# One graph stage, written in another order on four engines: gather, linear layers, maximum and head sums one pair later

## The chip, the cores and the metric

The kernel runs on one core of one Trainium2 chip. The metric is the device time of a whole run in microseconds (us). All engines of the core work at once and meet only at semaphores: TensorE (PE), VectorE (DVE), ScalarE (ACT), GpSimd (POOL) and SyncE (SP), which issues the transfers.

## What is computed

The reference is one graph attention layer with a residual, and one feed-forward layer with a choice of experts. 32 graphs of 256 nodes with 128 features pass through both. The change is in the first part of the graph layer, whose core is:

```python
x0 = _layernorm(x)                                  # 32 graphs, 256 nodes, 128 features
Xq = (x0 @ W_lin.T).reshape(bt, n, h, dh)           # 4 heads of 32
Xv = (x0 @ W_val.T).reshape(bt, n, h, dh)
e = einsum('behd,hd->beh', leaky_relu(Xq[:, src] + Xq[:, dst], 0.2), a)   # 256 edges
e = e + log(A0[src, dst] + EPS)
attn = softmax of e over the edges of one source node
Y = segment_sum(attn[..., None] * Xv[:, dst], src)
x = x + Y @ W_out.T
...
x = x + ffn(_layernorm(x))                          # routing, two experts of eight, layer norm
```

## The kernel before, in words

The 32 graphs are worked on as 16 pairs (`NP`). In the first stage pair n goes through these steps, each on the engine named:

1. VectorE: `statistics` (4 `bn_stats` into `stats`) and `means` (4 `bn_aggr` into `mean_var`).
2. GpSimd: `layer_norm_shift` gives `minus_mean`, `var_eps`, `rstd` (a power) and `shift`, all of 128x4.
3. The normed pair `z`, 128x512: VectorE writes its first half (`normed`, two `tensor_scalar` of 128x128, L288), ScalarE the second (two `activation`, L428).
4. ScalarE rounds `z` to `z_hi` (L434). VectorE takes the rest, `z_lo` = `z` - `z_hi` (L605). The two together keep the precision of float32 in the cheaper matmul type.
5. TensorE: the gather, 8 matmuls of 512 columns, `z_hi` and `z_lo` against the table `gather`, into two PSUM banks. It picks for each edge the sum of source and target node, and the target node.
6. ScalarE copies the result to `gathered` (128x1024, L438).
7. TensorE: the linear layers, 4 matmuls with W_lin and 4 with W_val (the trace shows each float32 matmul as two).
8. ScalarE: `q_low` = 0.2 q (L443) and the copy `v_sb` (L445).
9. VectorE: the maximum of q and `q_low` is the leaky ReLU, `act_q` (L610).
10. GpSimd multiplies it by `a` (`times_a`, L268, written to `weighed`, which shares the tile `u`). VectorE does it for the last pair.
11. VectorE sums each head (L622, into `raw_logits`, which shares the tile `attn`).

After the 16 pairs the attention softmax runs over all graphs at once, then the second graph stage, routing and the feed-forward stage.

There is no scheduler. Each engine runs its own program in the order written. `turns` calls `turn(i, r)` for i = 0, 1, 2, ...: the first turns and the last ones are written out, and those between are a hardware loop of two turns a pass. Inside a turn `live(i - k)` means "pair i - k, if there is one", so k is how many turns behind the newest pair a step works. The buffers `z`, `z_hi`, `z_lo`, `stats`, `gathered`, `q_low`, `act_q` and the PSUM banks exist twice, for even and odd pairs. Where an order needs it, an engine waits for another's semaphore, as in `pe.wait_ge(z_lo_ready, n + 1)`.

SyncE loads `x` in 8 chunks of two pairs each. VectorE waits for chunk 0 before turn 0, for chunk 1 in turn 2, and for the other six between turns 3 and 4:

```python
            for n in range(2, XCH):
                dve.wait_ge(x_in[n], 16)
            turns(dve, 6, turn, 4)
```

Between turns 3 and 4 VectorE also picks the edge weights from the adjacency matrix (`adj_pick`, `adj_edge`, `same`). TensorE runs idle matmuls (`stay_warm`) where it would wait long.

## Time and profile before

| | |
|---|---|
| time of the three runs shown | 287.34 us median, 285.16 lowest, 287.62 highest |
| profiled execution, first to last instruction (its span) | 284.2 us |
| profiled execution, whole | not listed apart; the fastest run is 1.0 us above the span |
| TensorE clock granted, mean | 0.977 of full |
| first stage, first gather to last linear layer | 16.6 to 78.2 us |
| of it the stretch in a steady rhythm | 34 to 66 us |

The profile gives, for one execution, each engine's instructions with start and duration, the idle time in front of an instruction and what ended it, and the clock that TensorE was granted. A duration in the trace is a little longer than the distance to the next instruction of the same engine where they follow without a wait, because they overlap. So the length of a turn is read from starts, not from durations. All times count from the start of the span.

### The profile page before, as it was taken

Reading aid. Unit: us, or ns where it says so; the run is one execution under the profiler, and the core shown is the slowest. Engines: PE = TensorE matmul, PEld = TensorE weight load, DVE = VectorE, ACT = ScalarE, POOL = GpSimd, SP = SyncE. Lnnn points to the kernel's source line nnn. Section 1 sums busy time; section 2 is a strip of 40 time slices with the busy share of each in tenths; the row PEclk is TensorE's granted clock in tenths of the full one; section 3 lists DMA queues with packets and bytes.
Section 4 is the critical chain, followed back from the end, with each engine's and each line's share of the span. In section 5 each row is a group of like instructions: output and inputs, shape, how many; then the busy total and the mean of one; then the engine's idle time right before and its main releaser. Section 6 shows DMA issues by size and latency. Waiting matters only on the chain.

```text
span 284.2 us, 5960 instructions
## 1 busy us (share of the span) xinstructions
PE 260.0 (91%) x1555; PEld 230.3 (81%) x1555; DVE 237.0 (83%) x818; ACT 185.0 (65%) x429; POOL 142.8 (50%) x230
## 2 busy tenths in 40 slices
PE   5899999999984899999988799999999999999970
PEld 3788888888872799999966599999989898989850
DVE  3988999999688389999874525689999999999985
ACT  1259898888722115757785779988878787878400
POOL 2376776767546025654660605455555555555421
PEclk9999999999998699999999889999999999999997
DMA  5993000000000000000000000011111111111122
GB/s 152 356 365 130 0 0 0 0 0 1 1 2 0 1 0 2 0 0 0 0 0 3 0 1 2 0 37 38 37 37 37 37 37 37 37 37 37 43 68 74
DMA packets 10092, 11.43 MB, mean 40 GB/s; under 512 B 856, under 2 KB 9696, under 8 KB 9824
## 3 DMA queue, kind: packets, MB, share of 16 engines
q1 hardware_dynamic: 10080, 11.29, 11.8%
q8 instruction: 5, 0.08, 0.1%
q14 instruction: 7, 0.06, 0.1%
HBM read 7.10 MB, written 4.19 MB: 40 GB/s over the span
## 4 chain that ended last, share of the span: by engine, by line
PE 49%; DVE 31%; issue 8%; POOL 4%; DVEq 3%; ACT 3%; DMA 1%; POOLq 0%; SPq 0%; ACTq 0%
PE psum L867 43%; DVE z L288 5%; DVE stats L276 5%; PE psum L1006 3%; DVE x_sb L817 2%; DVE mean_var L282 2%; DVE q_low L857 2%; POOL rstd L254 2%; PE psum L957 2%; DVE act_q L610 2%; DVE gathered L838 1%; DVE attn L622 1%; DVE yT L827 1%; DMA edges_col_i<-in_edges_col 1%; DVE attn L682 1%
## 5 line engine op out<-in xcount | busy, mean ns | idle before, releaser
L523 ACT ACTIVATE hT<-psum,b_sel 128x256 f32<-128x256 f32 x128 | 50.6, 488 | 22.1 <-PE psum L867 21.6
L867 PE MATMUL psum<-hT,gathered 128*128 128x256 f32 x256 | 60.3, 379 | 0.0
L867 PE MATMUL psum<-z_hi,w_sel 128*128 128x256 f32 x256 | 57.7, 310 | 0.1
L254 POOL TENSOR_TENSOR rstd<-var_eps,minus_half 128x4 f32<-128x4 f32 x48 | 49.8, 1037 | 3.8
L867 PEld LDWEIGHTS psum<-hT,gathered 128*128 128x128 f32 x256 | 46.3, 190 | 5.0
L867 PEld LDWEIGHTS psum<-z_hi,w_sel 128*128 128x128 f32 x256 | 42.9, 195 | 1.1 <-issue 0.3
L838 DVE TENSOR_SCALAR gathered<-w_sb,weight_bc 128x256 f32 x64 | 36.8, 633 | 1.4 <-DVE b_mix L804 0.8
L502 ACT CAST w_sel<-w_parts 128x512 fp32r x64 | 37.1, 649 | 0.4 <-issue 0.4
L867 PE MATMUL psum<-z_lo,w_sel 128*128 128x256 f32 x128 | 36.8, 288 | 0.0
L252 POOL TENSOR_TENSOR var_eps<-mean_var,ln_eps 128x4 f32<-128x4 f32 x48 | 9.7, 201 | 48.3 <-DVE mean_var L282 48.3
L867 PE MATMUL psum<-spread,av 128*128 128x256 f32 x128 | 31.8, 395 | 1.3 <-DVE av L714 1.3
L867 PE MATMUL psum<-count_row,ones 128*128 128x256 f32 x114 | 30.1, 413 | 2.3 <-POOL ln_eps L341 2.3
L867 PEld LDWEIGHTS psum<-nets_sb,gathered 128*128 128x128 f32 x256 | 30.9, 191 | 1.4
L402 POOL TENSOR_TENSOR z_lo<-v_sb,z_hi 128x512 fp32r<-128x512 f32 x16 | 20.9, 1304 | 22.0 <-ACT z_hi L496 22.0
L867 PE MATMUL psum<-nets_sb,gathered 128*128 128x128 f32 x256 | 31.0, 275 | 0.0
L260 POOL TENSOR_TENSOR minus_mean<-mean_var,minus_one 128x4 f32<-128x4 f32 x32 | 6.7, 210 | 47.3 <-DVE mean_var L282 45.4
L461 ACT COPY yT<-psum 128x512 f32<-128x512 f32 x16 | 9.4, 587 | 29.5 <-PE psum L867 29.5
L867 PEld LDWEIGHTS psum<-spread,av 128*128 128x128 f32 x128 | 24.4, 200 | 4.7 <-issue 1.7
L867 PE MATMUL psum<-gather,z_hi 128*128 128x512 f32 x64 | 26.9, 420 | 0.5 <-DVE z_lo L605 0.2
L276 DVE BATCH_NORM_STATS2 stats<-x_sb 128x6 f32 (+1 forms) x128 | 27.2, 273 | 0.0
L867 PEld LDWEIGHTS psum<-count_row,ones 128*128 128x128 f32 x114 | 22.5, 207 | 5.4 <-POOL ln_eps L341 2.3
L867 PEld LDWEIGHTS psum<-z_lo,w_sel 128*128 128x128 f32 x128 | 24.9, 195 | 0.7
(138 smaller groups left out, 487.7 us busy)
## 6 DMA issues: line engine op xcount, KB each, us to landing
x_sb<-in_x SPq DMA_DIRECT2D x8, 512.0 KB, 8.7
out_y<-x_sb SPq DMA_DIRECT2D x16, 256.0 KB, 2.1
hT<-in_w SPq DMA_DIRECT2D x1, 1024.0 KB, 7.0
w_sb<-in_w SPq DMA_DIRECT2D x1, 1024.0 KB, 9.0
adj_sb<-in_adj SPq DMA_DIRECT2D x1, 256.0 KB, 5.7
nets_sb<-in_nets SPq DMA_DIRECT2D x1, 192.0 KB, 3.8
edges_row_i<-in_edges_row SPq DMA_DIRECT2D x1, 128.0 KB, 2.6
a_sb<-in_a_row SPq DMA_DIRECT2D x1, 64.0 KB, 5.5
```

The costliest lines, as they stand in the source:

```text
L252: nc.gpsimd.tensor_tensor(cut(var_eps, s, T), var, ln_eps[:, :], ALU.add).then_inc(var_eps_ready, 1)
L254: nc.gpsimd.tensor_tensor(cut(rstd, s, T), cut(var_eps, s, T), minus_half[:, :], ALU.pow).then_inc(scale_ready, 1)
L260: nc.gpsimd.tensor_tensor(cut(minus_mean, s, T), mean, minus_one[:, :], ALU.mult)
L276: last = nc.vector.bn_stats(cut(stats, s, T * 6, t * 6, 6), src[:, t * D:(t + 1) * D])
L288: last = nc.vector.tensor_scalar(dst[:, t * D:(t + 1) * D], src[:, t * D:(t + 1) * D], cut(mean_var, s, 2 * T, 2 * t, 1), cut(rstd, s, T, ...
L402: nc.gpsimd.tensor_tensor(cut(uT_lo, r, G * N), cut(uT_sb, i, G * N), cut(uT_hi, r, G * N).bitcast(f32), ALU.subtract).then_inc(uT_lo_read ...
L461: nc.scalar.copy(cut(yT, s, G * N), banks[s]).then_inc(y_copied, 1)
L502: last = nc.scalar.copy(cut(w1_sel, (s * G + g) * TOP + k, 2 * EW) .rearrange("p (h e) -> p h e", h=2), chosen)
L523: last = nc.scalar.activation(cut(hT, ((s * G + g) * TOP + k) * FC + c, N), banks[2 * g + k][:, c * N:(c + 1) * N], ACT.Gelu, bias=b1_sel[ ...
L838: last = nc.vector.tensor_scalar(cut(w2_sel, r * G * TOP + m, FC * D), w2_sb[:, bass.ds(offsets[m], EW)], cut(weight_bc, i, G * 2 * TOP, g ...
L867: return nc.tensor.matmul(out_, lhsT, rhs, start=start, stop=stop)
L1006: last = nc.tensor.transpose(banks[6 + s][:, t * P:(t + 1) * P], cut(sT, s * T + t, P), ident[:])
```

## The change

Only the order of the first graph stage and the lags in it change; no operation is added or removed. With i the turn:

| engine | order within a turn before (pair) | order now (pair) |
|---|---|---|
| VectorE | z (i-2), means (i-1), statistics (i), z_lo (i-2), maximum (i-5), head sums (i-6) | maximum (i-6), head sums (i-7), means (i-1), statistics (i), z_lo (i-3), z (i-2) |
| ScalarE | z, z_hi (i-2), gathered (i-3), q_low, v (i-4) | q_low, v (i-5), gathered (i-4), z, z_hi (i-2) |
| GpSimd | scale and shift (i-1), times a (i-5) | times a (i-6), scale and shift (i-1) |
| TensorE | gather (i-2), linear layers (i-3) | gather (i-3), linear layers (i-4) |

Two waits are added: GpSimd's `minus_mean` waits for `z_act_ready` of two pairs before, and VectorE's means wait for `z_dve_ready` of two pairs before. On TensorE the order of the matmuls stays; only where its loop begins moves.

```diff
--- before.py
+++ after.py
@@ -222,9 +222,9 @@
             return not isinstance(n, int) or 0 <= n < NP
-        def turns(eng, lag, turn, first=0):
-
-            head = max(lag + lag % 2, 2)
+        def turns(eng, lag, turn, first=0, head=2):
+
+            head = max(lag + lag % 2, head)
             for i in range(first, head):
                 turn(i, i % 2)
             with eng.Fori(head // 2, NP // 2) as j:
@@ -349,14 +349,16 @@
             pool.wait_ge(nets_in, 32)
             def turn(i, r):
+                if live(i - 6) and not (isinstance(i, int) and i - 6 == NP - 1):
+                    n, s = i - 6, r
+                    pool.wait_ge(leaky_ready, n + 1)
+                    times_a(nc.gpsimd, n, s, weighed_ready)
                 if live(i - 1):
                     n, s = i - 1, (r + 1) % 2
+                    if not isinstance(n, int) or n >= 2:
+                        pool.wait_ge(z_act_ready, n - 1)
                     pool.wait_ge(means_ready, n + 1)
                     layer_norm_shift(pool, n, s, 0, shift1_ready)
-                if live(i - 5) and not (isinstance(i, int) and i - 5 == NP - 1):
-                    n, s = i - 5, (r + 1) % 2
-                    pool.wait_ge(leaky_ready, n + 1)
-                    times_a(nc.gpsimd, n, s, weighed_ready)
             turn(0, 0)
             turn(1, 1)
             turn(2, 0)
@@ -366,7 +368,7 @@
                 nc.gpsimd.tensor_scalar(cut(target_hot, k, N), count_row[:], sorted_col[:, 2 * k + 1:2 * k + 2],
                                         None, ALU.is_equal).then_inc(hots_ready, 1)
             turn(3, 1)
-            turns(pool, 5, turn, 4)
+            turns(pool, 6, turn, 4)
             pool.wait_ge(same_ready, 1)
@@ -421,6 +423,17 @@
             def turn(i, r):
+                if live(i - 5):
+                    n, s = i - 5, (r + 1) % 2
+                    act.wait_ge(q_ready, n + 1)
+                    nc.scalar.mul(cut(q_low, s, G * E), banks[4 + s], SLOPE).then_inc(q_low_ready, 1)
+                    act.wait_ge(v_ready, n + 1)
+                    nc.scalar.copy(cut(v_sb, n, G * K * D), banks[6 + s]).then_inc(v_copied, 1)
+                if live(i - 4):
+                    n, s = i - 4, r
+                    act.wait_ge(gather_ready, n + 1)
+                    nc.scalar.copy(cut(gathered, s, G * 2 * E), psum[:, 2 * s * 512:(2 * s + G) * 512]
+                                   ).then_inc(gathered_copied, 1)
                 if live(i - 2):
                     n, s = i - 2, r
                     act.wait_ge(shift1_ready, n + 1)
@@ -432,18 +445,7 @@
                     act.wait_ge(z_act_ready, n + 1)
                     act.wait_ge(z_dve_ready, n + 1)
                     nc.scalar.copy(cut(z_hi, s, T * D), cut(z, s, T * D)).then_inc(z_hi_ready, 1)
-                if live(i - 3):
-                    n, s = i - 3, (r + 1) % 2
-                    act.wait_ge(gather_ready, n + 1)
-                    nc.scalar.copy(cut(gathered, s, G * 2 * E), psum[:, 2 * s * 512:(2 * s + G) * 512]
-                                   ).then_inc(gathered_copied, 1)
-                if live(i - 4):
-                    n, s = i - 4, r
-                    act.wait_ge(q_ready, n + 1)
-                    nc.scalar.mul(cut(q_low, s, G * E), banks[4 + s], SLOPE).then_inc(q_low_ready, 1)
-                    act.wait_ge(v_ready, n + 1)
-                    nc.scalar.copy(cut(v_sb, n, G * K * D), banks[6 + s]).then_inc(v_copied, 1)
-            turns(act, 4, turn)
+            turns(act, 5, turn)
             act.wait_ge(adj_picked, 2)
@@ -581,40 +583,21 @@
             def turn(i, r):
                 if isinstance(i, int) and i in (0, 2):
                     dve.wait_ge(x_in[i // 2], 16)
-                if live(i - 1):
-                    dve.wait_ge(stats_ready, i)
-                if live(i - 2):
-                    n, s = i - 2, r
-                    dve.wait_ge(scale_ready, n + 1)
-                    normed(cut(z, s, T * D), cut(x_sb, n, T * D), s, range(C), z_dve_ready)
-                if live(i - 1):
-                    means((r + 1) % 2)
-                if live(i):
-                    statistics(cut(x_sb, i, T * D), r)
-                if isinstance(i, int) and i == 2:
-
-                    dve.wait_ge(sorted_copied, 1)
-                    for c in range(C):
-                        chain(nc.vector.tensor_scalar(cut(source_of, c, E), cut(sorted_row, 0, E),
-                                                      node_col[:, c:c + 1], None, ALU.is_equal),
-                              prep_steps, prep, False)
-                    assert prep[0] == PREP_SOURCE
-                if live(i - 2):
-                    n, s = i - 2, r
-                    dve.wait_ge(z_hi_ready, n + 1)
-                    nc.vector.tensor_tensor(cut(z_lo, s, T * D), cut(z, s, T * D),
-                                            cut(z_hi, s, T * D).bitcast(f32), ALU.subtract).then_inc(z_lo_ready, 1)
-                if live(i - 5):
-                    n, s = i - 5, (r + 1) % 2
+                if live(i - 6):
+                    n, s = i - 6, r
                     dve.wait_ge(q_low_ready, n + 1)
                     nc.vector.tensor_tensor(cut(act_q, s, G * E), banks[4 + s], cut(q_low, s, G * E),
                                             ALU.max).then_inc(leaky_ready, 1)
-                if isinstance(i, int) and i == NP + 4:
+                if isinstance(i, int) and i == NP + 5:
                     dve.wait_ge(leaky_ready, NP)
                     times_a(nc.vector, NP - 1, (NP - 1) % 2, last_weighed_ready)
-                if live(i - 6):
-                    n, s = i - 6, r
+                if live(i - 1):
+                    dve.wait_ge(stats_ready, i)
+                    if not isinstance(i, int) or i >= 3:
+                        dve.wait_ge(z_dve_ready, i - 2)
+                if live(i - 7):
+                    n, s = i - 7, (r + 1) % 2
                     if isinstance(n, int) and n == NP - 1:
                         dve.wait_ge(last_weighed_ready, 1)
                     else:
@@ -622,6 +605,27 @@
                     nc.vector.tensor_reduce(cut(raw_logits, n, G * K * H),
                                             cut(weighed, s, G * K * D).rearrange("p (m d) -> p m d", d=DH),
                                             AX.X, ALU.add).then_inc(logits_ready, 1)
+                if live(i - 1):
+                    means((r + 1) % 2)
+                if live(i):
+                    statistics(cut(x_sb, i, T * D), r)
+                if live(i - 3):
+                    n, s = i - 3, (r + 1) % 2
+                    dve.wait_ge(z_hi_ready, n + 1)
+                    nc.vector.tensor_tensor(cut(z_lo, s, T * D), cut(z, s, T * D),
+                                            cut(z_hi, s, T * D).bitcast(f32), ALU.subtract).then_inc(z_lo_ready, 1)
+                if live(i - 2):
+                    n, s = i - 2, r
+                    dve.wait_ge(scale_ready, n + 1)
+                    normed(cut(z, s, T * D), cut(x_sb, n, T * D), s, range(C), z_dve_ready)
+                if isinstance(i, int) and i == 2:
+
+                    dve.wait_ge(sorted_copied, 1)
+                    for c in range(C):
+                        chain(nc.vector.tensor_scalar(cut(source_of, c, E), cut(sorted_row, 0, E),
+                                                      node_col[:, c:c + 1], None, ALU.is_equal),
+                              prep_steps, prep, False)
+                    assert prep[0] == PREP_SOURCE
             for i in range(2):
                 turn(i, i)
@@ -650,7 +654,7 @@
                                     ALU.is_equal).then_inc(same_ready, 1)
             for n in range(2, XCH):
                 dve.wait_ge(x_in[n], 16)
-            turns(dve, 6, turn, 4)
+            turns(dve, 7, turn, 4)
             sm = [0]
@@ -898,8 +902,8 @@
             def turn(i, r):
-                if live(i - 2):
-                    n, s = i - 2, r
+                if live(i - 3):
+                    n, s = i - 3, (r + 1) % 2
                     pe.wait_ge(z_lo_ready, n + 1)
                     for g in range(G):
                         for c in range(C):
@@ -908,8 +912,8 @@
                                           cut(gather, c, 2 * E),
                                           c == 0 and part is z_hi, c == C - 1 and part is z_lo)
                     last.then_inc(gather_ready, 1)
-                if live(i - 3):
-                    n, s = i - 3, (r + 1) % 2
+                if live(i - 4):
+                    n, s = i - 4, r
                     pe.wait_ge(gathered_copied, n + 1)
                     if not isinstance(n, int) or n >= 2:
                         pe.wait_ge(leaky_ready, n - 1)
@@ -927,7 +931,7 @@
             for i in range(4):
                 turn(i, i % 2)
             pe.wait_ge(adj_picked, 1)
-            turns(pe, 3, turn, 4)
+            turns(pe, 4, turn, 4, head=6)
             pe.wait_ge(ident_set, 2)
```

Where an order matters it is shown as each engine's own list of instructions, before and now. The names are tiles; `psum` stands for any bank.

ScalarE at the end of the stage, before: the last turn that has everything (z of pair 15, gather copy of pair 14, q_low and v of pair 13), then the two turns that drain it:

```order
L428 ACTIVATE z<-x_sb,shift,rstd 128x128 x2
L434 CAST z_hi<-z 128x512
L438 COPY gathered<-psum 128x1024
L443 ACTIVATE q_low<-psum 128x512
L445 COPY v_sb<-psum 128x512
L438 COPY gathered<-psum 128x1024
L443 ACTIVATE q_low<-psum 128x512
L445 COPY v_sb<-psum 128x512
L443 ACTIVATE q_low<-psum 128x512
L445 COPY v_sb<-psum 128x512
```

The same place now (q_low and v of pair 12, gather copy of pair 13, z of pair 15, and the drain as far as q_low of pair 15):

```order
L429 ACTIVATE q_low<-psum 128x512
L431 COPY v_sb<-psum 128x512
L435 COPY gathered<-psum 128x1024
L441 ACTIVATE z<-x_sb,shift,rstd 128x128 x2
L447 CAST z_hi<-z 128x512
L429 ACTIVATE q_low<-psum 128x512
L431 COPY v_sb<-psum 128x512
L435 COPY gathered<-psum 128x1024
L429 ACTIVATE q_low<-psum 128x512
L431 COPY v_sb<-psum 128x512
L435 COPY gathered<-psum 128x1024
L429 ACTIVATE q_low<-psum 128x512
```

The copy of a pair's gather, and with it `z` and `z_hi` of a later pair, moved from ahead of the copy of `v_sb` to behind it.

VectorE between turns 3 and 4, before, with what each instruction waits for:

```order
L282 BN_AGGR mean_var<-stats 128x2 x4
L276 BN_STATS stats<-x_sb 128x6 x4
L605 TENSOR_TENSOR z_lo<-z,z_hi 128x512 [waits z_hi_ready]
L644 TENSOR_TENSOR av<-psum,av 128x512 [waits adj_rows_ready,hots_ready]
L646 TENSOR_REDUCE adj_edge<-av 128x2 [waits adj_picked]
L649 TENSOR_TENSOR same<-sorted_row 128x255
L288 TENSOR_SCALAR z<-x_sb,mean_var,rstd 128x128 [waits x_in6,x_in7,x_in5,stats_ready,x_in4,scale_ready,x_in3,x_in2]
```

The same place now:

```order
L648 TENSOR_TENSOR av<-psum,av 128x512 [waits adj_rows_ready,hots_ready]
L650 TENSOR_REDUCE adj_edge<-av 128x2 [waits adj_picked]
L653 TENSOR_TENSOR same<-sorted_row 128x255
L282 BN_AGGR mean_var<-stats 128x2 [waits x_in6,x_in7,x_in5,stats_ready,x_in4,z_dve_ready,x_in3,x_in2]
L282 BN_AGGR mean_var<-stats 128x2 x3
L276 BN_STATS stats<-x_sb 128x6 x4
L615 TENSOR_TENSOR z_lo<-z,z_hi 128x512 [waits z_hi_ready]
```

The `z_lo` of pair 1 moved from ahead of the wait for the last six chunks of `x` to behind it, with a set of means and of statistics in between.

VectorE in one turn, before (the first turn behind the loop, which has no statistics left):

```order
L288 TENSOR_SCALAR z<-x_sb,mean_var,rstd 128x128 x2
L282 BN_AGGR mean_var<-stats 128x2 x4
L605 TENSOR_TENSOR z_lo<-z,z_hi 128x512
L610 TENSOR_TENSOR act_q<-psum,q_low 128x512
L622 TENSOR_REDUCE attn<-u 128x16
```

One turn now (turn 7, ahead of the loop):

```order
L589 TENSOR_TENSOR act_q<-psum,q_low 128x512
L605 TENSOR_REDUCE attn<-u 128x16
L282 BN_AGGR mean_var<-stats 128x2 x4
L276 BN_STATS stats<-x_sb 128x6 x4
L615 TENSOR_TENSOR z_lo<-z,z_hi 128x512
L288 TENSOR_SCALAR z<-x_sb,mean_var,rstd 128x128 x2
```

`z` moved from shortly behind the maximum, whose result starts GpSimd's multiplication, to the end of the turn.

## Rows read from the trace of the kernel before

**Rows 1.** Busy time of the engines, from the page: us, share of span, instructions.

```profile
PE 260.0 (91%) x1555; PEld 230.3 (81%) x1555; DVE 237.0 (83%) x818; ACT 185.0 (65%) x429; POOL 142.8 (50%) x230
```

**Rows 2.** Table of stretches: length, each engine's busy us, TensorE clock, DMA share, GB/s.

```profile
27.00:66.00 39.00, 38.78 (x243) 33.63 (x242) 39.00 (x130) 33.31 (x62) 28.34 (x51) 1.00 0.00 0
```

**Rows 3.** Timeline of VectorE: start us, duration us, instruction; one early row, one steady turn.

```profile
22.09 0.61 DVE L288 TENSOR_SCALAR z<-x_sb,mean_var,rstd 128x128 f32<-128x128 f32 x2
...
40.22 0.67 DVE L605 TENSOR_TENSOR z_lo<-z,z_hi 128x512 fp32r<-128x512 f32 x1
...
42.01 1.19 DVE L288 TENSOR_SCALAR z<-x_sb,mean_var,rstd 128x128 f32 x2
43.12 0.36 DVE L282 BATCH_NORM_AGGREGATE mean_var<-stats 128x2 f32<-128x6 f32 x4
43.41 0.83 DVE L276 BATCH_NORM_STATS2 stats<-x_sb 128x6 f32 x4
44.17 0.67 DVE L605 TENSOR_TENSOR z_lo<-z,z_hi 128x512 fp32r<-128x512 f32 x1
```

**Rows 4.** Timeline of GpSimd, the same turn, and one late row.

```profile
40.06 1.01 POOL L254 TENSOR_TENSOR rstd<-var_eps,minus_half 128x4 f32<-128x4 f32 x1
...
41.57 1.29 POOL L268 TENSOR_TENSOR u<-act_q,a_sb 128x512 f32<-128x512 f32 x1 [0.22 <-DVE act_q L610]
...
67.69 1.50 POOL L254 TENSOR_TENSOR rstd<-var_eps,minus_half 128x4 f32<-128x4 f32 x1
```

**Rows 5.** Timeline of TensorE, early turns: first gather matmul, linear layers, next gather.

```profile
22.21 0.48 PE L867 MATMUL psum<-gather,z_hi 128*128 128x512 f32 x1
...
24.16 1.95 PE L867 MATMUL psum<-nets_sb,gathered 128*128 128x128 f32 x16
25.86 0.48 PE L867 MATMUL psum<-gather,z_hi 128*128 128x512 f32 x1
```

**Rows 6.** Timeline of VectorE where it waits for the last chunks of x.

```profile
19.57 0.60 DVE L288 TENSOR_SCALAR z<-x_sb,mean_var,rstd 128x128 f32<-128x128 f32 x2 [0.66 <-DMA x_sb<-in_x]
```

**Rows 7.** Timeline of TensorE: last matmul of gather 0, first of gather 1.

```profile
18.41 0.39 PE L867 MATMUL psum<-gather,z_lo 128*128 128x512 f32 x1
18.64 0.40 PE L867 MATMUL psum<-gather,z_hi 128*128 128x512 f32 x1
```

**Rows 8.** Timeline of ScalarE in a turn in which it waited for TensorE.

```profile
26.23 0.59 ACT L445 COPY v_sb<-psum 128x512 f32 x1 [0.22 <-PE psum L867]
26.71 0.88 ACT L428 ACTIVATE z<-x_sb,shift,rstd 128x128 f32 x2
27.62 0.62 ACT L434 CAST z_hi<-z 128x512 fp32r<-128x512 f32 x1
```

**Rows 9.** Timeline of ScalarE at the end of the stage.

```profile
71.14 0.62 ACT L434 CAST z_hi<-z 128x512 fp32r<-128x512 f32 x1 [0.75 <-DVE z L288]
...
74.70 1.01 ACT L438 COPY gathered<-psum 128x1024 f32<-128x1024 f32 x1 [1.06 <-PE psum L867]
75.61 0.60 ACT L443 ACTIVATE q_low<-psum 128x512 f32<-128x512 f32 x1
76.49 0.59 ACT L445 COPY v_sb<-psum 128x512 f32<-128x512 f32 x1 [0.27 <-PE psum L867]
```

**Rows 10.** Timeline of VectorE, the last z_lo.

```profile
71.78 0.69 DVE L605 TENSOR_TENSOR z_lo<-z,z_hi 128x512 fp32r<-128x512 f32 x1 [0.74 <-ACT z_hi L434]
```

**Rows 11.** Timeline of TensorE: last gather begins, linear layers of pairs 14 and 15.

```profile
72.53 0.50 PE L867 MATMUL psum<-gather,z_hi 128*128 128x512 f32 x1 [0.24 <-DVE z_lo L605]
...
74.51 3.73 PE L867 MATMUL psum<-nets_sb,gathered 128*128 128x128 f32 x32
```

**Rows 12.** Timeline of TensorE: what it did behind two of its waits.

```profile
7.91 1.22 PE L867 MATMUL psum<-placed,ones_r 128*128 128x512 f32 x2 [1.86 <-DVE placed L570]
...
91.62 0.69 PE L942 MATMUL psum<-ident,attn 128*128 128x128 f32 x2 [3.91 <-DVE attn L682]
```

**Rows 13.** Table of stretches, after the second of these waits; the clock is third from the end.

```profile
93.64:97.00 3.36, 3.36 (x8) 2.73 (x9) 0.45 (x1) 0.00 (x0) 0.00 (x0) 0.50 0.01 2
```

24 lines of the change are left out of this document (12 added, 12 removed).

## The prediction, made before the changed kernel ran

> **What bounds the kernel now.** I read the page first. TensorE is busy for 91% of the span and VectorE for 83% [rows 1], but that mixes stages, and only the first one is rewritten. So the table of stretches comes next, for 27 to 66 us: TensorE has 38.78 us of work records in 39.00 us and VectorE has 39.00 [rows 2]. Both look full, and only the order of their instructions tells which sets the pace.
>
> On VectorE's timeline the same step comes back after 44.17 - 40.22 = 3.95 us, and no row of that turn has idle time in front [rows 3]. Sixteen pairs, one per turn. TensorE can go faster: in the early turns it takes 24.16 - 22.21 = 1.95 us for the gather and 25.86 - 24.16 = 1.70 us for the linear layers, 3.65 us a pair with no idle time [rows 5]. So VectorE sets the pace in the steady part, TensorE in the first turns.
>
> Why VectorE needs 3.95 us is seen in one instruction group. The two halves of `z` take 0.61 us in the early row and 1.19 us in the steady turn [rows 3]. In the steady turn GpSimd's multiplication (L268) runs from 41.57 to 42.86 us [rows 4], and `z` starts at 42.01 within it and ends at 43.20. VectorE stood still beside GpSimd for 1.19 - 0.61 = 0.58 us. Without it a turn would be 3.95 - 0.58 = 3.37 us.
>
> **The change, part by part.**
>
> *The stall of z.* In the new order `z` comes last in the turn, behind maximum, head sums, means, statistics and `z_lo`. The multiplication starts 0.75 us or so after the maximum does and lasts 1.29 us [rows 4]; `z` now starts 3.37 - 0.52 = 2.85 us after the maximum. So the 0.58 us go, VectorE falls to 3.37 us a turn, and it is no longer what paces the stage. What is late next is the question. TensorE's 3.65 is a floor.
>
> *A longer loop through ScalarE.* ScalarE now copies `v_sb` of pair k before it touches the gather of pair k+1, and only then makes `z` and `z_hi` of pair k+3. That gives a ring: linear layers k, copy of v k, copy of gather k+1, `z` and `z_hi` k+3, `z_lo` k+3, gather k+3, linear layers k+2. Its links, all from starts:
> - linear layers to copy of v: 26.23 - 24.16 = 2.07 [rows 5, 8]
> - that copy to the next instruction: 26.71 - 26.23 = 0.48 [rows 8]
> - copy of the gather to the next: 75.61 - 74.70 = 0.91 [rows 9]
> - ScalarE's half of `z` to `z_hi`: 27.62 - 26.71 = 0.91 [rows 8]
> - `z_hi` to `z_lo`: 71.78 - 71.14 = 0.64 [rows 9, 10]
> - `z_lo` to the gather: 72.53 - 71.78 = 0.75 [rows 10, 11]
> - gather to linear layers: 74.51 - 72.53 = 1.98 [rows 11]
>
> The sum is 7.74 us, and it leads from pair k to k+2, so 3.87 us a pair. That is above TensorE's 3.65 and above VectorE's 3.37. Before, `z_hi` stood ahead of both copies and this ring did not exist. So of the 0.30 us that a turn could gain (3.95 to 3.65) some 0.08 are left. From gather 1 to gather 15 the ring is passed seven times: 7 x 7.74 = 54.2 us. Before it was 72.53 - 18.64 = 53.9 us [rows 7, 11], since the early turns already ran at 3.65. **Sum of the middle: +0.3 us.** VectorE has 0.5 us of slack a turn under this pace; that covers the added wait for `z_dve_ready`, which is for an instruction of the turn before.
>
> *The start.* Gather 1 needs `z_lo` of pair 1. Before, that stood ahead of the wait for the last six chunks of `x`, and gather 1 followed gather 0 at once at 18.64 [rows 7]. Now it stands behind. The wait ended at 19.57, after 0.66 us of idle time that a transfer ended [rows 6], and the transfers are the same in both kernels. Behind it come means, 43.41 - 43.12 = 0.29, statistics, 44.17 - 43.41 = 0.76 [rows 3], then `z_lo` to gather, 0.75: 19.57 + 1.80 = 21.37. The linear layers of pair 0 stand behind gather 1 on TensorE, so nothing fills the gap. Gather 0 itself still follows the adjacency product, since `z_lo` of pair 0 comes only about 1 us later than before and that slack was there (an estimate from the same links). **Start: 21.37 - 18.64 = +2.7 us.** GpSimd's early turns and the one more written-out turn of TensorE lie beside this wait and cost nothing; without it they would have cost some tenths at most.
>
> *The end.* Once no gather is left, TensorE's next work is the linear layers of pair 15, and they need the copy of gather 15. Before, ScalarE made that copy while TensorE did pair 14, and 14 and 15 ran back to back in 3.73 us [rows 11]. Now the copy waits for v of pair 14: 76.49 - 74.51 = 1.98 until that copy starts [rows 9, 11], 0.48 to the next instruction, 1.01 for the gather copy [rows 9] and 0.06 to TensorE, 3.53, then 1.95 for pair 15 [rows 5], 5.48 together. **End: 5.48 - 3.73 = +1.75 us.** Maximum, multiplication and head sums behind pair 15 keep their order on VectorE, so the softmax starts as much later.
>
> *GpSimd.* Its turn is 1.25 for the multiplication and 1.7 for the four small ones, 2.9 in 3.87. The new wait for `z_act_ready` is met by then: ScalarE's `z` ends before the multiplication does. But the small instructions now run beside `z_lo` and `z`. What that costs is not in the trace as such; the nearest rows bound it. When `rstd` started first (40.06), `z_lo` at 40.22 took its usual 0.67 us [rows 3, 4]: nothing for VectorE. When `z_lo` starts first, `rstd` takes 1.50 instead of 1.01 us [rows 4]: 0.49 for GpSimd, which fits its slack of 0.9. I take nothing, the nearest row; the upper end is the collision below. The Trainium skill, SBUF — State Buffer, section Who interferes with whom, says that a VectorE instruction with two SBUF inputs and a GpSimd instruction that reads SBUF exclude each other for the whole of the earlier one. By that rule `z_lo` at 40.22 should have stood until 41.07, and the trace shows that it did not; for the multiplication beside `z` the trace agrees (0.58 us lost).
>
> **The sum:** 0.3 + 2.7 + 1.75 = +4.8 us on a span of 284.2, so 289.0. The profiled run is on the short side: the fastest run is 285.16, the median 287.34. On the median it gives 292.1; the later stages only start later. About 1%, 2.9 us, is what a measurement of this kernel can tell from no change.
>
> **The rivals.**
>
> *The clock falls in the gap (33%).* TensorE's last work of gather 0 starts at 18.41 and ends at 18.80 [rows 7], and it would idle until 21.37, 2.6 us. A wait of 1.86 us left the clock at full; in that of 3.91 us it fell to half [rows 12], 1.2 GHz, and was still there for 3.36 us of steady matmuls [rows 13]. 2.6 lies between. If it falls, 3.36 us at half speed lose 1.7 us, and the ring does not give them back: 293.8. Against: most rows nearby keep the full clock, and transfers and VectorE make no difference to it.
>
> *TensorE's own pace (12%).* If the ring is shorter than its links, since some overlap, the middle runs at 3.65: 14 x 3.65 = 51.1, a gain of 2.8 against 53.9. With start and end, +1.7: 289.0. For it: 7.74 is only 0.44 above 2 x 3.65.
>
> *Collision (5%).* `rstd` now starts about 3.5 us after `z_lo` and would still run for 0.7 us when the next `z_lo` is due. If it holds VectorE off all that time, each of seven passes of the ring gains 0.7: +4.9 more, 297. The rule of the Trainium skill above, SBUF — State Buffer, Who interferes with whom, would have it so. Rows 3 and 4 speak against it.
>
> *VectorE's stall is all there is (3%), the other side.* The place is the steady turn, the price 0.58 us of it. If neither ring nor TensorE held the stage, 14 turns of 3.37 are 47.2 us, 6.7 less than before; with start and end -2.2 us, 285.1. It decides from a turn of (53.9 - 4.45) / 14 = 3.53 us on, and TensorE has not gone below 3.65 in any row. That is why I hardly believe it.
>
> **How the numbers follow.** My forecast has 47%: 292.1, by its own terms 290.5 to 293 (the landing of the last chunk may move by half a microsecond, the links by a few hundredths each). The range takes in TensorE's own pace at 289.0 and the fallen clock at 293.8 with half a microsecond on top: 289.0 to 294.3. Left out are the collision, the other side, and the edges of the cases. Faster by over 1%: the 3% of the other side. Within 1% (to 290.2): TensorE's pace, 12%, and 2% of mine, 14%. Slower by over 1%: 83%.
>
> **What would show it.** In the changed profile `z` should take 0.6 us in the steady turns and nothing of GpSimd's multiplication lie beside it. `z_lo` should wait for ScalarE's `z_hi` in every second turn or in each, at 3.8 to 3.9 us a pair. TensorE should idle from 18.8 to about 21.4 us, ended by `z_lo`, and once more for 1.5 to 1.8 us before the linear layers of pair 15, ended by ScalarE's copy. The clock between 21 and 25 us decides the first rival. I am wrong if VectorE has no idle time and turns of 3.9 (then the collision or another stall took the place of the old one), or if gather 1 starts before 20 us (then the wait for `x` did not bind).

## The result and the profile after

The changed kernel took 293.17 us in the median of four runs (291.07 to 293.97), against 286.5 us (285.16 to 287.62) for the kernel before. The ratio is 1.0224, with a 95% interval of 1.0171 to 1.0277: it is slower. The profiled execution has a span of 288.9 us, 4.7 more than before, and took 291.07 us in all. The prediction was 292.1 us in a range of 289.0 to 294.3, and 289.0 for the span.

A second comparison, made later with the same kernel, gave 291.55 against 287.05 us, ratio 1.0168 (1.0124 to 1.0211), again slower. Where the two comparisons differ is taken up below.

The table of stretches over the steady part (columns as in [rows 2]):

```profile
27.00:66.00 39.00, 38.92 (x242) 32.84 (x241) 33.64 (x126) 34.74 (x62) 28.45 (x50) 1.00 0.00 1
```

VectorE fell from 39.00 us of work in 39.00 to 33.64, and yet the same stretch holds no more pairs: TensorE did 242 matmuls where it had done 243. VectorE's timeline in one turn now (start, duration, instruction, idle time in front and what ended it):

```profile
43.70 0.69 DVE L615 TENSOR_TENSOR z_lo<-z,z_hi 128x512 fp32r<-128x512 f32 x1 [0.46 <-ACT z_hi L447]
44.31 0.60 DVE L288 TENSOR_SCALAR z<-x_sb,mean_var,rstd 128x128 f32 x2
44.82 0.68 DVE L589 TENSOR_TENSOR act_q<-psum,q_low 128x512 f32<-128x512 f32 x1
45.42 0.68 DVE L605 TENSOR_REDUCE attn<-u 128x512 f32 x1
...
46.30 0.84 DVE L276 BATCH_NORM_STATS2 stats<-x_sb 128x6 f32 x4
47.60 0.69 DVE L615 TENSOR_TENSOR z_lo<-z,z_hi 128x512 fp32r<-128x512 f32 x1 [0.46 <-ACT z_hi L447]
```

and GpSimd's multiplication in the same turn:

```profile
45.59 1.29 POOL L268 TENSOR_TENSOR u<-act_q,a_sb 128x512 f32<-128x512 f32 x1 [0.78 <-DVE act_q L589]
```

`z` takes 0.60 us instead of 1.19 [rows 3]: the multiplication (45.59 to 46.88) no longer lies beside it. But `z_lo` has 0.46 us of idle time in front, ended by ScalarE's `z_hi`, and the turn is 47.60 - 43.70 = 3.90 us. One stall went and a wait took its place. The waits of the stage, summed from 18 to 82 us (waiting instruction, what it waited for: us, times, longest):

```profile
POOL u L268 <- DVE act_q L589: 16.5, 15, 2.6
DVE z_lo L615 <- ACT z_hi L447: 9.6, 13, 1.5
ACT v_sb L431 <- PE psum L871: 5.3, 15, 0.4
...
PE psum L871 <- DVE z_lo L615: 2.1, 1, 2.1
...
PE psum L871 <- ACT gathered L435: 1.6, 1, 1.6
POOL minus_mean L260 <- ACT z L441: 1.6, 6, 0.6
```

GpSimd's 16.5 us cost nothing, it has time, and neither does its last row, the added wait for `z_act_ready`. The two rows of TensorE are the start and the end of the stage, one wait each. The second and third are the ring. Its links in one passage, TensorE first, then ScalarE, then VectorE:

```profile
46.41 2.00 PE L871 MATMUL psum<-nets_sb,gathered 128*128 128x128 f32 x16
48.35 0.50 PE L871 MATMUL psum<-gather,z_hi 128*128 128x512 f32 x1
50.32 2.00 PE L871 MATMUL psum<-nets_sb,gathered 128*128 128x128 f32 x16
52.24 0.50 PE L871 MATMUL psum<-gather,z_hi 128*128 128x512 f32 x1
```

```profile
48.54 0.59 ACT L431 COPY v_sb<-psum 128x512 f32 x1 [0.39 <-PE psum L871]
49.02 1.02 ACT L435 COPY gathered<-psum 128x1024 f32<-128x1024 f32 x1
49.93 0.88 ACT L441 ACTIVATE z<-x_sb,shift,rstd 128x128 f32 x2
50.84 0.62 ACT L447 CAST z_hi<-z 128x512 fp32r<-128x512 f32 x1
```

```profile
51.49 0.69 DVE L615 TENSOR_TENSOR z_lo<-z,z_hi 128x512 fp32r<-128x512 f32 x1 [0.45 <-ACT z_hi L447]
```

From the linear layers at 46.41: 2.13 to the copy of v, 0.48 to the copy of the gather, 0.91 to `z`, 0.91 to `z_hi`, 0.65 to `z_lo`, 0.75 to the gather at 52.24, and 50.32 - 48.35 = 1.97 from a gather to its linear layers. The sum is 7.80 us for two pairs, 3.90 each. The gathers at 48.35 and 52.24 are 3.89 apart.

The start. VectorE:

```profile
17.39 0.69 DVE L648 TENSOR_TENSOR av<-psum,av 128x512 f32<-128x512 f32 x1 [0.40 <-PE psum L871]
...
18.72 0.41 DVE L653 TENSOR_TENSOR same<-sorted_row 128x255 f32<-128x255 f32 x1
19.41 0.38 DVE L282 BATCH_NORM_AGGREGATE mean_var<-stats 128x2 f32<-128x6 f32 x4 [0.28 <-DMA x_sb<-in_x]
19.71 0.84 DVE L276 BATCH_NORM_STATS2 stats<-x_sb 128x6 f32<-128x128 f32 x4
20.46 0.68 DVE L615 TENSOR_TENSOR z_lo<-z,z_hi 128x512 fp32r<-128x512 f32 x1
```

TensorE, last matmul of gather 0 and first of gather 1:

```profile
18.74 0.39 PE L871 MATMUL psum<-gather,z_lo 128*128 128x512 f32 x1
...
21.29 0.47 PE L871 MATMUL psum<-gather,z_hi 128*128 128x512 f32 x1 [2.15 <-DVE z_lo L615]
```

Gather 1 starts at 21.29 instead of 18.64 [rows 7], behind 2.15 us of idle time. But only 0.28 us of VectorE's time in front of it were a wait for `x`. From 17.39 to 19.13 VectorE worked on the edge weights, after a wait of 0.40 us for TensorE's adjacency product.

The end. TensorE, linear layers of pairs 14 and 15, and ScalarE between them:

```profile
77.47 1.95 PE L871 MATMUL psum<-nets_sb,gathered 128*128 128x128 f32 x16
81.00 2.05 PE L871 MATMUL psum<-nets_sb,gathered 128*128 128x128 f32 x16 [1.59 <-ACT gathered L435]
```

```profile
79.45 0.59 ACT L431 COPY v_sb<-psum 128x512 f32<-128x512 f32 x1 [0.30 <-PE psum L871]
79.93 1.02 ACT L435 COPY gathered<-psum 128x1024 f32<-128x1024 f32 x1
```

Pairs 14 and 15, back to back before [rows 11], are now 3.53 us apart. The stage's last matmul ends at 83.05 instead of 78.24 us.

### The profile page after: what moved, and what is told of

The parts are those of the page before. It is cut to its first block, busy times and chain, and to the rows that moved or that the text cites. A ratio compares the mean times of both kernels' runs of the same rounds, so it can differ in the third digit from the quotient of the medians.

```text
span 288.9 us, 5947 instructions
## 1 busy us (share of the span) xinstructions
PE 261.3 (90%) x1555; PEld 229.6 (79%) x1555; DVE 229.3 (79%) x818; ACT 187.2 (65%) x429; POOL 141.9 (49%) x230
## 4 chain that ended last, share of the span: by engine, by line
PE 63%; DVE 21%; issue 6%; ACT 2%; DVEq 2%; POOL 2%; DMA 1%; POOLq 0%; SPq 0%
PE psum L871 58%; DVE stats L276 3%; DVE x_sb L821 3%; PE psum L1010 3%; DVE q_low L861 3%; DVE gathered L842 2%; PE psum L961 2%; DVE yT L831 1%; DVEq L242 1%; DVE mean_var L282 1%; DMA edges_col_i<-in_edges_col 1%; POOL rstd L254 1%; DVE attn L686 1%; ACT gathered L435 1%; DVE scan L685 1%
## 5 line engine op out<-in xcount | busy, mean ns | idle before, releaser
L871 PEld LDWEIGHTS psum<-nets_sb,gathered 128*128 128x128 f32 x256 | 30.2, 191 | 4.5 <-issue 2.1
L871 PE MATMUL psum<-nets_sb,gathered 128*128 128x128 f32 x256 | 31.7, 277 | 1.6 <-ACT gathered L435 1.6
L871 PE MATMUL psum<-count_row,ones 128*128 128x256 f32 x114 | 30.8, 420 | 2.3 <-POOL ln_eps L341 2.3
L268 POOL TENSOR_TENSOR u<-act_q,a_sb 128x512 f32<-128x512 f32 x15 | 19.3, 1285 | 16.5 <-DVE act_q L589 16.5
```

Of the source, the lines that this page charges most:

```text
L268: engine.tensor_tensor(cut(weighed, s, G * K * D).rearrange("p (m d) -> p m d", d=D), cut(act_q, s, G * K * D).rearrange("p (m d) -> p m d ...
L871: return nc.tensor.matmul(out_, lhsT, rhs, start=start, stop=stop)
```

## The experiments

All durations in this section come from the profiled execution of each kernel. Gather 0 started between 15.9 and 18.4 us in them, in one kernel at 16.51, 17.84 and 16.48. Most of that lies in 20 idle matmuls that TensorE runs ahead of the adjacency product. The same 20 in four kernels, whose gather 0 starts at 15.88 (changed kernel with filled gap), 16.58 (before), 16.93 (changed) and 18.07 (before, with z moved):

```profile
8.91 4.56 PE L871 MATMUL psum<-count_row,ones 128*128 128x256 f32 x20
...
9.64 5.57 PE L867 MATMUL psum<-count_row,ones 128*128 128x256 f32 x20
...
9.30 6.25 PE L871 MATMUL psum<-count_row,ones 128*128 128x256 f32 x20
...
9.66 7.03 PE L871 MATMUL psum<-count_row,ones 128*128 128x256 f32 x20
```

In the changed kernel's profile the granted clock is 0.50 in this stretch:

```profile
10.00:12.00 2.00, 2.00 (x6) 1.59 (x6) 1.97 (x8) 0.00 (x0) 1.57 (x4) 0.50 1.10 353
```

In the kernel before and in the one with z moved the column shows 1.00 there, and the matmuls are still slower than the 0.23 us each of the first row. So at the start of the span the durations say more than that column. How far gather 1 of the changed kernel lies behind gather 0 depends on it too: 4.36 us where gather 0 starts at 16.93, 4.55 where it starts at 16.54. Executions with gather 0 at nearly the same time are therefore compared below.

**The wait for x spread out.**

```diff
-                if isinstance(i, int) and i in (0, 2):
+                if isinstance(i, int) and i in (0, 2, 4, 6):
                     dve.wait_ge(x_in[i // 2], 16)
+                if isinstance(i, int) and i == 7:
+                    for c in range(4, XCH):
+                        dve.wait_ge(x_in[c], 16)
...
-            for n in range(2, XCH):
-                dve.wait_ge(x_in[n], 16)
```

> The changed kernel, with the wait for the last six chunks of x spread over turns 4, 6 and 7 of VectorE instead of all of it ahead of turn 4. Theory of the prediction (the wait for x holds gather 1): gather 1 starts close behind gather 0, at about 19.0 us instead of 21.29, and the time falls by about 2.3 us. Rival (the trace of the changed kernel has only 0.28 us of idle time there; VectorE was still busy with the edge weights until 19.13): gather 1 at about 21.0 us, 0.3 us gained, which is within noise.

Measured: 291.4 us (291.22 to 292.97), ratio to before 1.0188 (1.0141 to 1.0234), span 289.2. VectorE no longer waits for a transfer there; gather 1 starts at 21.62, gather 0 at 17.63. The time is that of the changed kernel. The distance of 3.99 us is less than 4.36, but the later start of gather 0 gives that by itself: 3.98 us in a kernel whose wait was not spread (ScalarE's order, second profile, gather 0 at 17.84). In this profile VectorE's block waited 1.55 us for the adjacency product. The wait for `x` is not what holds gather 1; that step of the prediction falls.

**z_lo of pair 1 ahead of the edge weights.**

```diff
                 if live(i - 3):                      # VectorE, in turn()
+                                                     # ... and i is not 4
+            dve.wait_ge(z_hi_ready, 2)
+            nc.vector.tensor_tensor(cut(z_lo, 1, T * D), cut(z, 1, T * D),
+                                    cut(z_hi, 1, T * D).bitcast(f32), ALU.subtract).then_inc(z_lo_ready, 1)
             dve.wait_ge(hots_ready, K)
             dve.wait_ge(adj_rows_ready, 1)
...
-            for i in range(4):                       # TensorE
+            for i in range(5):
                 turn(i, i % 2)
             pe.wait_ge(adj_picked, 1)
-            turns(pe, 4, turn, 4, head=6)
+            turns(pe, 4, turn, 5, head=6)
```

> The changed kernel, with z_lo of pair 1 ahead of VectorE's block for the edge weights (TensorE's wait for that block moves behind the linear layers of pair 0, which do not need its bank). If the order on VectorE makes the gap at the start: z_lo of pair 1 starts at about 17.7 us, gather 1 follows gather 0 without a gap at about 19.0, but the block now delays turn 4 and 5, so that gather 2 starts at about 23.4 us instead of 24.93: 1.5 us gained. Rival (the ring through ScalarE takes up what the start gains): nothing gained, the last linear layers still end at 83.0 us.

Measured: 289.29 us (288.7 to 291.41), ratio 1.0092 (1.0063 to 1.0122). Gather 0 starts at 17.65, gather 1 at 19.70 without a gap, gather 2 at 23.74. Gather 2 is 6.09 us behind gather 0, and from gather 0 to the end of the last linear layers (81.73) it is 64.08 us. With the wait for `x` spread, where gather 0 starts at the same time, these are 25.26 - 17.63 = 7.63 and 83.36 - 17.63 = 65.73 us. So 1.5 to 1.7 us of the loss are VectorE's order at the start (1.5 expected), and the ring does not take them back. The median is 2.3 us below that of the changed kernel's second comparison; what is left of it is not accounted for.

**The last copy of a gather first.**

```diff
+                if live(i - 4) and isinstance(i, int) and i == NP + 3:    # copy of gather 15
+                    ...
                 if live(i - 5):                                           # q_low, v
                     ...
-                if live(i - 4):
+                if live(i - 4) and not (isinstance(i, int) and i == NP + 3):
```

> The changed kernel, with the copy of gather 15 ahead of q_low and v of pair 14 on ScalarE, in that one turn. If the drain costs what the trace shows, the 1.59 us of TensorE idle time ahead of the linear layers of pair 15 go and the time falls by 1.6 us. Rival (q_low and v of pair 14, now behind a 1 us copy, hold the end instead): under 0.5 us gained.

Measured: 289.91 us (289.47 to 290.36), ratio 1.0125 (1.0087 to 1.0162), span 287.1. Pairs 14 and 15 run together in 3.73 us again:

```profile
77.43 3.73 PE L876 MATMUL psum<-nets_sb,gathered 128*128 128x128 f32 x32
```

The last one ends at 81.16 us with gather 15 at 75.46, against 83.05 and 75.50. Counted from gather 15 that is 1.85 us less (1.6 expected). The drain cost what the chain of copies says.

**ScalarE in another order.**

```diff
+                if live(i - 4): copy of gather (i-4)
                 if live(i - 5): q_low (i-5)
-                                v (i-5)
-                if live(i - 4): copy of gather (i-4)
                 if live(i - 2): z, z_hi (i-2)
+                if live(i - 5): v (i-5)
```

(each step with its own waits, unchanged)

> The changed kernel, with ScalarE's turn in another order: copy of gather (i-4), q_low (i-5), z and z_hi (i-2), v (i-5). The copy of v, which waits for the end of the linear layers, no longer stands ahead of z and z_hi. If the ring sets the pace at 3.90 us a pair, it falls to TensorE's 3.65 (14 turns, 3.5 us less), and the drain's 1.6 us go too: 4.5 to 5 us gained, the time of the kernel before or just under. Rival (VectorE and GpSimd collide and hold 3.9): the pace stays, only 1.6 us gained.

Measured: 288.88 us in the median of ten runs, 286.9 to 290.03, ratio 1.0066 (1.0032 to 1.0099); span of the profile 284.7. TensorE's first gather matmul of two pairs that follow each other:

```profile
43.20 0.48 PE L873 MATMUL psum<-gather,z_hi 128*128 128x512 f32 x1
...
46.85 0.48 PE L873 MATMUL psum<-gather,z_hi 128*128 128x512 f32 x1
```

3.65 us, TensorE's own pace, and so from gather 1 (21.29) to gather 15 (72.43). The stage ends at 78.11 us, 4.94 less than in the changed kernel. The ring set the pace, and nothing else stood behind it. Two copies were moved, v's to the end and the gather's to the front; which of them is needed was not tried apart. VectorE and GpSimd in the same turn:

```profile
45.49 0.67 DVE L617 TENSOR_TENSOR z_lo<-z,z_hi 128x512 fp32r<-128x512 f32 x1
```

```profile
45.69 1.33 POOL L254 TENSOR_TENSOR rstd<-var_eps,minus_half 128x4 f32<-128x4 f32 x1
```

`rstd` starts within `z_lo` and takes 1.33 us where it takes 1.01 alone [rows 4]; `z_lo` is not held. The collision comes out on GpSimd, which has the time.

The median is 1 to 2 us worse than this profile promises. The spans of the ten runs stand in two groups, 284.5 to 285.4 and 286.5 to 286.9, and the next two experiments ask why. The kernel before, which has no gap behind gather 0, has two groups as well, though closer: eight spans of 284.1 to 284.4 and six of 285.2 to 285.9, measured beside this one.

**The gap filled, with ScalarE's order and in the changed kernel itself.**

```diff
             for i in range(4):
                 turn(i, i % 2)
+            stay_warm(4, banks[3])
             pe.wait_ge(adj_picked, 1)
```

> The kernel with ScalarE's order alone changed, plus 4 idle matmuls on TensorE between gather 0 and gather 1, which take about 2.2 us and fill the gap of 2.6 us. Theory (the gap in some executions lets the clock fall and this makes the two groups of spans, 284.6 and 286.7): all spans are near 284.6. Rival (the groups come from where the clock falls in the softmax and in the routing, or from the start of the program): spans of both groups remain, and the median does not move by more than 0.3 us.

> The changed kernel itself with the same 4 idle matmuls in its gap. Theory (the clock falls in the gap in some executions): spans at 288.9 only, none at 290.6, the median 1 to 1.7 us lower. Rival (the gap has nothing to do with the clock): both 288.9 and 290.6 remain.

Measured with ScalarE's order: 286.72 us (286.25 to 287.71), ratio 0.9998 (0.9973 to 1.0023). Its ten spans are 284.1 to 285.5; the upper group is gone, five of ten before and none now, and the median is 2.2 us lower. (The two were measured on different chips, each beside the kernel before; against that the gain is 0.7%, about 2 us.) In the changed kernel: 291.75 us (291.23 to 292.07), ratio 1.0172 (1.0130 to 1.0213), spans 288.8 to 289.3, none at 290.6, but the time is no lower than that of the changed kernel's second comparison. The 1 to 1.7 us expected there are not shown.

**The same two kernels once more.**

> The changed kernel once more, for its spans and one more profile. Its four spans were 288.9, 290.6, 290.7 and 290.6; with the gap behind gather 0 filled they were 288.8 to 289.3. Theory (in some executions the clock falls in the gap): spans of both groups again, and a profile of the longer group has TensorE at half clock between 19 and 26 us and its gathers there slower. Rival (the difference lay in the chip or the hour): all spans in one group, or a long profile with full clock there.

> The kernel with ScalarE's order alone, profiled once more. Its ten spans were in two groups, 284.5 to 285.4 and 286.5 to 286.9; with the gap filled none was over 285.5. Theory: if this profile is of the long group, the clock is at half somewhere in 19 to 26 us and gather 2 starts 5 us or more behind gather 1 instead of 3.64. Rival: a profile of the long group with full clock there.

> The same kernel a third time, for the same question: one more draw of the two groups, with the same two readings.

Measured: the changed kernel 291.55 us (290.85 to 292.21), spans 288.7, 289.9, 289.1 and 288.7, so none of the longer group this time; its profile has full clock around the gap. The kernel with ScalarE's order had spans of 284.6 and 285.8. The first has full clock behind the gap. The second is the one looked for. Its table of stretches (the clock third from the end) and TensorE's timeline:

```profile
22.10:25.40 3.30, 3.30 (x13) 2.77 (x12) 2.07 (x11) 1.30 (x2) 1.62 (x4) 0.53 0.39 161
```

```profile
21.45 0.47 PE L873 MATMUL psum<-gather,z_hi 128*128 128x512 f32 x1 [2.76 <-DVE z_lo L617]
...
22.58 0.63 PE L873 MATMUL psum<-gather,z_hi 128*128 128x512 f32 x1
...
24.29 2.63 PE L873 MATMUL psum<-nets_sb,gathered 128*128 128x128 f32 x16
26.67 0.48 PE L873 MATMUL psum<-gather,z_hi 128*128 128x512 f32 x1
```

TensorE had been idle for 2.76 us, worked for 0.7 us at full clock, and then was granted half, 1.2 GHz: a gather matmul takes 0.63 us instead of 0.40, and gather 2 comes 26.67 - 21.45 = 5.22 us behind gather 1 instead of 3.65. 1.57 us are lost, and the stage ends at 79.84. Whether the clock falls differs from execution to execution of the same program. This execution had the longest gap of those profiled. In the six other profiles with this gap unfilled, its idle time was 1.76 to 2.56 us and the clock stayed full; what decides is open. For the changed kernel the fall is only a guess from its spans: no profile of it caught one in the gap. The span here is 285.8, while the upper group has 286.5 to 286.9, so that 0.7 to 1.1 us of that group have another source. The slower idle matmuls ahead of gather 0 are a candidate, for the groups of the kernel before too; no profile of an upper group was taken.

**z moved in the kernel before.**

```diff
+                if live(i - 1): means (i-1)
+                if live(i): statistics (i)
                 if live(i - 2): z (i-2)
-                if live(i - 1): means (i-1)
-                if live(i): statistics (i)
-                if live(i - 2): z_lo (i-2)
                 if live(i - 5): maximum (i-5)
                 if live(i - 6): head sums (i-6)
+                if live(i - 2): z_lo (i-2)
```

(with the waits that this order needs)

> The kernel before, lags and other engines untouched, with VectorE's turn as means, statistics, z, maximum, head sums, z_lo. z no longer lies beside GpSimd's multiplication, but z_lo, which reads two tiles from SBUF, does: it starts about 0.45 us into it. If such an instruction is held by the multiplication as z was: z takes 0.6 us, z_lo about 1.1 to 1.2 instead of 0.67, a turn stays at 3.9 us or so and the time within 0.5% of the kernel before. Rival (it is not held, as z_lo beside rstd was not): z_lo 0.67, the pace 3.65, 2.5 to 3 us gained.

Measured: 289.82 us (289.48 to 290.42), ratio 1.0105 (1.0062 to 1.0148). VectorE and GpSimd in a steady turn:

```profile
46.60 1.40 DVE L627 TENSOR_TENSOR z_lo<-z,z_hi 128x512 fp32r<-128x512 f32 x1
```

```profile
46.18 1.27 POOL L268 TENSOR_TENSOR u<-act_q,a_sb 128x512 f32<-128x512 f32 x1
```

`z_lo` takes 1.40 us instead of 0.69, in all ten steady turns between 1.385 and 1.434. It reads two tiles from SBUF and is held by the multiplication, by 0.7 us, more than `z` was. The gathers are 4.05 us apart instead of 3.95. The time was to stay within 0.5% and is 1.05% longer. From gather 0 to the end of the linear layers the stage takes 63.23 us against 61.66, 1.57 more; the profile's gather 0 also starts 1.49 us later, behind the slow idle matmuls shown above, and whether the order has a part in that was not tested. So the gain needs an order in which neither `z` nor `z_lo` lies beside the multiplication, and the changed kernel's VectorE order is one. I had the sign of the hold right and its size low, 0.7 instead of 0.5.

**The start and ScalarE together.** ScalarE's order as above, the wait for `x` spread as above, and:

```diff
-            for i in range(2, 4):                    # VectorE; the edge weights stand behind these turns
+            for i in range(2, 5):
                 turn(i, i % 2)
...
-            turns(dve, 7, turn, 4)
+            turns(dve, 7, turn, 5)
-            for i in range(4):                       # TensorE
+            for i in range(5):
                 turn(i, i % 2)
             pe.wait_ge(adj_picked, 1)
-            turns(pe, 4, turn, 4, head=6)
+            turns(pe, 4, turn, 5, head=6)
```

> The changed kernel with three edits: ScalarE's order copy of gather, q_low, z and z_hi, v; VectorE's block for the edge weights behind turn 4 instead of ahead of it (TensorE's wait for it behind the linear layers of pair 0); the wait for x spread over turns 4, 6 and 7. If start, ring and drain are three costs that add up: gather 1 follows gather 0 at once, gather 2 comes about 5.8 us after gather 0 (8.4 in the kernel with ScalarE's order alone), every pair after it at 3.65 us, the last linear layers end at about 75.5 us against 78.2 before the change, and the time is 2.5 us below the kernel before, about 283.5. Rival (the start is held by transfers or by z of pairs 2 and 3, which ScalarE now makes late): gather 2 or 3 waits again and at most 1 us is gained on the kernel before.

Measured: 284.73 us in the median of ten runs (284.17 to 286.18), against 287.26 for the kernel before on the same chip, ratio 0.9923 (0.9900 to 0.9946). It beats both kernels. TensorE's timeline at the start:

```profile
16.67 0.58 PE L874 MATMUL psum<-gather,z_hi 128*128 128x512 f32 x1
...
19.07 0.50 PE L874 MATMUL psum<-gather,z_hi 128*128 128x512 f32 x1 [0.20 <-DVE z_lo L620]
...
22.96 0.47 PE L874 MATMUL psum<-gather,z_hi 128*128 128x512 f32 x1
```

Gather 1 follows gather 0 with 0.20 us of idle time, gather 2 comes 6.3 us behind gather 0 (5.8 expected), all later ones at 3.65 us, and the linear layers end at 76.13 us, 2.1 before those of the kernel before. The three costs add up, and with the start repaired the two groups of spans are gone: nine of ten are 282.0 to 282.8, the tenth 283.4.

## Where the prediction held and where not, point by point

- **The stall of z** went as said, 1.19 to 0.60 us in the steady turns, and VectorE's own work fell to 33.64 us of 39.
- **The ring through ScalarE** took its place. Predicted 7.74 us for two pairs, measured 7.80; the difference lies in the first link, 2.13 instead of 2.07. From gather 1 to gather 15 it was to be 54.2 us and was 75.50 - 21.29 = 54.2, against 53.9 before. That both agree to the tenth is partly luck: the first pair ran at 3.64 us, before the ring had closed, and the steady ones at 3.90 instead of 3.87. The experiment with ScalarE's order shows that this ring alone held the pace.
- **The start** has the right size and in part a wrong cause. Predicted +2.7 us, measured 21.29 - 18.64 = +2.65. Gather 0 starts 0.35 us later here than before; in the second profile of the changed kernel, where it starts at 16.54, gather 1 starts at 21.09, +2.45. So some 0.2 us of the agreement is luck. The step that failed is "Behind it come means...", with the wait for `x` as what holds gather 1. I had the wait's end, 19.57, from a row that showed 0.66 us of idle time [rows 6], and took it for the bound. The work in front of it, the block for the edge weights, ends only at 19.13 in the new order. The wait added 0.28, and spreading it gained nothing that can be told from noise. What holds gather 1 is that its `z_lo` was put behind that block, which itself waits for the adjacency product, and behind one set of means and statistics, in the order of VectorE.
- **The end:** predicted +1.75, measured (83.05 - 75.50) - (78.24 - 72.53) = +1.84. Undoing it in one turn gave back 1.85.
- **GpSimd and collisions:** I took nothing for them, and nothing came. In the steady turns `rstd` starts just ahead of `z_lo`, which takes its usual 0.69 us (47.60, shown above):

```profile
47.51 1.09 POOL L254 TENSOR_TENSOR rstd<-var_eps,minus_half 128x4 f32<-128x4 f32 x1
```

  Where `z_lo` starts first, `rstd` gives way, as its row of 1.50 us had said. One statement missed: the new wait for `z_act_ready` was not met by then, it held `minus_mean` six times, 1.6 us in all, within GpSimd's slack. The Trainium skill, SBUF — State Buffer, section Who interferes with whom, has such a pair exclude each other for the whole of the earlier one. For the multiplication beside `z_lo` the trace agrees (1.40 us instead of 0.69); for `rstd` first and `z_lo` second it does not (0.67 at 40.22, [rows 3, 4], and 0.69 at 47.60). So the rival built on that rule had the right mechanism for a large GpSimd instruction and the wrong one for a power of 128x4.
- **The sum:** +4.8 on the span predicted, 4.7 measured; the stage itself ends 4.81 later.
- **The clock** was the first rival at 33%. It occurs: 1.57 us lost in the execution that shows it, against 1.7 worked out. It is not part of the profiled execution, but it may be of the three others of the first comparison, whose spans are 290.6 and 290.7; no profile shows it. The step under it that failed is "A wait of 1.86 us left the clock at full". The two matmuls behind that wait take 1.22 us [rows 12], and the same two take 0.74 in the changed kernel:

```profile
8.31 0.74 PE L871 MATMUL psum<-placed,ones_r 128*128 128x512 f32 x2 [2.26 <-DVE placed L572]
```

  So TensorE ran slower than full clock there, as it had ahead of the wait (8 idle matmuls in 3.78 us), and the row says nothing of how short a wait is harmless. Here, behind 2.26 us of idle time, full speed was followed by the granted 0.50 of 10 to 12 us.
- **From span to median** I added the same 4.8 to the median. Between the medians it was 6.7 us in the first comparison and 4.5 in the second. The kernel before has 1.8 us around its span in all the later runs listed (the 1.0 given ahead compared two different executions); the changed kernel has 2.1 to 3.3. This part of the 293.17 us was in no step of mine. I also started from a median of 287.34 that was 286.5 with the fourth run; without that the sum gives 291.3, so the 292.1 is nearer by luck.

TensorE's own pace, the second rival, was ruled out by its own rows: it comes only once v's copy stands last on ScalarE. VectorE's stall as the only bound, the other side, is ruled out by the 3.65 us that TensorE keeps even with VectorE free.

## What to carry to other kernels

When an engine's stall is removed, write down for every other engine the chain that leads from one of its waits back to itself, and divide it by the pairs that it spans. Here that sum of seven links gave the new pace to within 0.03 us, and it said what to move: a copy that waits for the end of the matmuls and that nobody needs soon goes last in its engine's turn. In fill and drain look at what is ahead of each operand in program order, and ask of a wait in the trace not when it ended but how much of the time in front of it was idle.

## What the runs showed of the hardware

- Four idle matmuls in a gap of 2 to 3 us of TensorE took the kernel with ScalarE's order from a ratio of 1.0066 to 0.9998, with no span in the upper group (five of ten without them). Gather 1 started no earlier for it. That the clock falls less often is the likely reason; it rests on one profile of a fall. In the changed kernel, compared with its second measurement, they made no difference (1.0168 and 1.0172).
- The pace of TensorE near the start is not the same in every execution of one program: in three profiles of the kernel with ScalarE's order the same 20 idle matmuls took 6.03, 6.25 and 6.85 us. In the first two the granted clock is 0.50 from 10 to 12 us.
- The time outside the span is not a constant of the chip: 1.8 us for the kernel before and for the one with z moved, 2.1 to 3.5 for the changed kernel and its variants, with the same inputs and transfers. What it is made of no run here shows.
- A VectorE instruction with two tiles of SBUF as inputs was held for 0.7 us by a GpSimd multiplication of 128x512, and not at all by a GpSimd power of 128x4 that had started 0.16 us before it.
